# Block-diagonal attention on smaller TensorE tiles, v laid on the diagonal by DMA, and a chunk loop written out

## The chip, the cores and the metric

One core of a Trainium2 chip runs the whole program. The metric is the device time of one execution in microseconds. PE is TensorE, DVE is VectorE, ACT is ScalarE, POOL is GpSimd and SP is SyncE, which here only issues DMAs.

## The reference

8192 tokens (64 rows of 128 ids) go through one layer: an embedding with a correction by domain, attention with a residual, and an expert layer with a gate.

```python
base = emb_table[token_ids]; dom = domain_map[token_ids]     # DIM = 256, 8 domains or -1
out = base
for d in range(8):
    expanded = einsum('bsd,ed->bse', base, W_exp[d])         # 32 wide
    out = out + 0.1 * einsum('bse,de->bsd', expanded, W_proj[d]) * (dom == d)
h = out
q, k, v = heads(LN(h) @ Wq.T + bq), ...                      # 16 heads of 16
q = q / (sqrt(16) * exp(beta))
scores = q @ k.T + bias      # key seen if not later and a multiple of 4 rows away
h = h + softmax(scores) @ v @ Wo.T + bo
logits = LN(h) @ Wg + bg                                     # 8 experts
h = h + (LN(h) @ We + be) * max(softmax(logits))
```

With a distance of 4 rows, a column of 64 rows falls into four causal sequences of 16 tokens each. All sums are fp32.

## The kernel before, in words

The ids are ordered on the host so that each sequence of 16 is contiguous. 32 chunks of 256 tokens (two tiles `t` of 128 tokens) pass through a software pipeline written by hand: there are 37 steps, and in step n every engine runs its own list of stages, each for the chunk that its lag gives (`chunk_of(lag)` is chunk n - lag, lags 0 to 5). The list in each engine's `step` is the order of its instructions; nothing else schedules. Semaphores count finished stages, and every stage starts with the waits it needs. Steps 0 to 9 and 30 to 36 are written out; steps 10 to 29 are a loop on every engine of five passes with four steps each (`run_steps`, line 43 on), and semaphore values and buffer addresses in it come from registers.

One chunk takes this way. POOL gathers the embedding rows (L302) and the domain ids (L306) by indirect DMA. PE transposes the rows (`turn`, L752, with features on the partitions afterwards). Weight products of fp32 quality are three fp32r passes over a high and a low part (12 matmuls of 256 or 264 columns per product; `features_out` L763 and `tokens_out` L774). After the expert product (w_exp) DVE masks it by domain, w_proj and the residual give h1, POOL and DVE make the LayerNorm's numbers, ACT normalises (L410), PE transposes xn1 (L752), then come q, k and v.

Attention works on blocks of 32 tokens (two sequences). ACT saves k (L439), DVE multiplies it by four slot masks (`spread_k`, L629) so that of every group of four heads only one is non-zero in each copy, and ACT saves q (L451). `score_product` (L861) is called for t = 0 and t = 1 at two places of the step; each call has 16 fp32 matmuls with 64 rows, a stationary tile of 32 queries and 128 moving columns (four masked copies of 32 keys). `mask_scores`, `take_max`, POOL's `shift_scores` (L358), ACT's exponential (L471) and DVE's block transpose (`turn_probs`) follow for each t. ACT writes v straight from PSUM onto the diagonal of `v_diag` in 16 copies of 32 partitions (L463); `v_diag` was cleared at the start by DVE (L566), and holds a row of ones for the softmax's sum.
After it come the division by the sum, wo with the second residual, LayerNorm, `feed_forward` (wf: FFN and gate columns together), the gate's largest probability (`shift_gate`, L664 and L667, exponential L432) and the output, which SP stores (L286). PE's order in a step: k, w_proj, transposes of context, xn2 and base, v, domains, q, wo, w_exp, score of t = 0, transpose of xn1, wf, context, score of t = 1.

```python
for b in range(BLOCKS):                        # score_product(c, t)
    for u in range(4):
        rows = slice(64 * (u % 2), 64 * (u % 2) + 64)
        last = pe.matmul(ps_scores[t][32 * u:32 * u + 32, 4 * b:4 * b + 4, :],
                         q_t[c.par][rows, u // 2, cols],
                         k_slots[c.par][rows, u // 2, :, cols], start=True, stop=True)
```

## Time and profile before

| | |
|---|---|
| timed runs, us | 595.5, 598.19, 594.78; median 595.5 |
| span of the profiled execution, us | 592.7 |
| busy, us (share) | PE 542.9 (92%), DVE 465.9 (79%), ACT 401.8 (68%), POOL 368.2 (62%) |
| DMA | 20.08 MB moved, mean 34 GB/s |
| chain that ended last, by engine | PE 74%, DVE 11%, issue 8%, ACT 4% |

The profile is of one execution, and the page gives its time as the span from its first to its last instruction; the timed median lies 2.8 us above it. Differences are read inside the span. "Issue" is time in which an engine waited for nothing that the profile shows. L with a number is a line of the kernel. PE's clock is given as the granted share of full speed (2.4 GHz).

### The profile page before, as it was taken

Reading aid. Unit: us, or ns where it says so; the run is one execution under the profiler, and the core shown is the slowest. Engines: PE = TensorE matmul, PEld = TensorE weight load, DVE = VectorE, ACT = ScalarE, POOL = GpSimd, SP = SyncE. Lnnn points to the kernel's source line nnn. Section 1 sums busy time; section 2 is a strip of 40 time slices with the busy share of each in tenths; the row PEclk is TensorE's granted clock in tenths of the full one; section 3 lists DMA queues with packets and bytes.
Section 4 is the critical chain, followed back from the end, with each engine's and each line's share of the span. In section 5 each row is a group of like instructions: output and inputs, shape, how many; then the busy total and the mean of one; then the engine's idle time right before and its main releaser. Section 6 shows DMA issues by size and latency. Waiting matters only on the chain.

```text
span 592.7 us, 20123 instructions
## 1 busy us (share of the span) xinstructions
PE 542.9 (92%) x7370; PEld 504.3 (85%) x7370; DVE 465.9 (79%) x1120; ACT 401.8 (68%) x1066; POOL 368.2 (62%) x552
## 2 busy tenths in 40 slices
PE   2579999999999988999799997999979999999973
PEld 2468999999999978999699997999979999999863
DVE  3668879888888886888878885789858889888873
ACT  3249787777877773777767785777747877777841
POOL 5467876667766773667756665666646676644330
PEclk9799999999999997999999998999989999999998
DMA  5000001110111011010111101011100111100011
GB/s 166 18 20 21 20 20 38 38 38 29 29 38 30 27 40 35 22 37 20 39 39 37 34 24 39 20 38 37 38 22 20 37 38 38 37 20 20 19 38 35
DMA packets 20989, 20.08 MB, mean 34 GB/s; under 512 B 8740, under 2 KB 18854, under 8 KB 20902
## 3 DMA queue, kind: packets, MB, share of 16 engines
q1 hardware_dynamic: 15782, 10.36, 5.7%
q0 software_dynamic: 5120, 8.43, 5.1%
q8 instruction: 70, 1.15, 0.8%
q14 instruction: 17, 0.14, 0.1%
HBM read 10.39 MB, written 8.39 MB: 32 GB/s over the span
## 4 chain that ended last, share of the span: by engine, by line
PE 74%; DVE 11%; issue 8%; ACT 4%; POOL 2%; DMA 1%; DVEq 1%; POOLq 0%; ACTq 0%
PE ps L774 27%; PE ps L763 20%; PE ps L861 10%; PE ps L880 10%; PE ps L752 7%; ACT v_diag L463 4%; DVE ln_raw L586 2%; DVE out_sb L685 2%; DVE ctx_lo L578 2%; DVE h L612 1%; POOL base L302 1%; DVE scores L636 1%; DMA dom_int<-domain_map,id_sb 1%; DVE ln_stat L591 0%; PE ps L798 0%
## 5 line engine op out<-in xcount | busy, mean ns | idle before, releaser
L463 ACT ACTIVATE v_diag<-ps 32x128 f32<-32x128 f32 x512 | 137.2, 268 | 5.6
L358 POOL TENSOR_TENSOR shifted<-scores,score_max 128x512 f32<-128x512 f32 x64 | 67.1, 1049 | 45.1 <-DVE score_max L642 43.7
L302 POOL DMA_INDIRECT base<-emb_table,id_sb x64 | 66.4, 1038 | 30.3 <-issue 27.7
L410 ACT ACTIVATE xn<-h,ln_shift,ln_rstd 128x256 f32<-128x256 f32 x128 | 69.8, 597 | 7.8 <-POOL ln_shift L333 4.8
L306 POOL DMA_INDIRECT dom_int<-domain_map,id_sb x64 | 60.7, 949 | 19.5 <-issue 19.5
L323 POOL TENSOR_TENSOR ln_var<-ln_stat,eps 128x2 f32<-128x2 f32 x64 | 13.2, 207 | 95.2 <-DVE ln_stat L591 94.3
L880 PE MATMUL ps<-v_diag,probs_t 128*32 128x68 f32 x2048 | 70.3, 304 | 0.0
L861 PE MATMUL ps<-k_slots,q_t 64*32 64x128 f32 x2048 | 69.0, 272 | 0.1
L880 PEld LDWEIGHTS ps<-v_diag,probs_t 128*32 128x32 f32 x2048 | 60.9, 126 | 4.7 <-issue 0.3
L861 PEld LDWEIGHTS ps<-k_slots,q_t 64*32 64x32 f32 x2048 | 51.9, 106 | 11.5 <-issue 7.3
L417 ACT ACTIVATE base_hi<-ps 128x512 fp32r<-128x512 f32 x32 | 19.2, 599 | 59.5 <-PE ps L752 59.5
L422 ACT ACTIVATE expert_hi<-expert_t 128x512 fp32r<-128x512 f32 x32 | 20.2, 632 | 53.6 <-DVE expert_t L600 52.1
L763 PE MATMUL ps<-xn_hi,wk_hi 128*128 128x256 f32 x128 | 39.9, 312 | 15.4 <-issue 13.4
L629 DVE TENSOR_SCALAR k_slots<-k_t,const_sb 128x512 f32<-128x512 f32 x128 | 53.5, 482 | 0.0
L675 DVE TENSOR_REDUCE gate_sum<-gate_exp 128x2 f32<-128x16 f32 x32 | 5.4, 170 | 59.3 <-ACT gate_exp L432 59.3
L586 DVE BATCH_NORM_STATS2 ln_raw<-h 128x6 f32<-128x256 f32 x128 | 47.9, 417 | 1.2
L326 POOL TENSOR_TENSOR ln_rstd<-ln_var,minus_half 128x2 f32<-128x2 f32 x64 | 45.6, 712 | 5.0
L578 DVE TENSOR_TENSOR xn_lo<-ps,xn_hi 128x512 fp32r<-128x512 f32 x64 | 43.1, 673 | 6.8 <-ACT xn_hi L417 5.4
L342 POOL TENSOR_TENSOR expert_lo<-expert_t,expert_hi 128x512 fp32r<-128x512 f32 x32 | 41.9, 1310 | 5.2 <-ACT expert_hi L422 4.4
L649 DVE STREAM_TRANSPOSE probs_t<-probs 128x512 f32<-128x512 f32 x64 | 44.5, 698 | 0.0
L642 DVE TENSOR_REDUCE score_max<-scores 128x16 f32<-128x512 f32 x64 | 43.6, 681 | 1.1
L636 DVE TENSOR_TENSOR scores<-ps,const_sb 128x512 f32<-128x512 f32 x64 | 43.7, 682 | 0.3 <-PE ps L861 0.3
(122 smaller groups left out, 1893.3 us busy)
## 6 DMA issues: line engine op xcount, KB each, us to landing
out<-out_sb SPq DMA_DIRECT2D x32, 256.0 KB, 2.2
base<-emb_table,id_sb POOLq DMA_INDIRECT x64
dom_int<-domain_map,id_sb POOLq DMA_INDIRECT x64, 2.3
id_sb<-ids SPq DMA_DIRECT2D x32, 1.0 KB, 1.8
w_exp_sb<-w_exp SPq DMA_DIRECT2D x1, 256.0 KB, 2.8
w_proj_sb<-w_proj SPq DMA_DIRECT2D x1, 256.0 KB, 3.0
wq_sb<-wq SPq DMA_DIRECT2D x1, 256.0 KB, 2.8
wk_sb<-wk SPq DMA_DIRECT2D x1, 256.0 KB, 3.3
```

Source lines behind the costliest of these rows:

```text
L302: pool.indirect_dma_start(base[c.par][:, t, :], None, emb_table, bass.IndirectOffsetOnAxis(id_sb[c.par][:, t:t + 1], 0))\
L306: pool.indirect_dma_start(dom_int[c.par][:, t:t + 1], None, domain_map, bass.IndirectOffsetOnAxis(id_sb[c.par][:, t:t + 1], 0))\
L358: pool.tensor_tensor(shifted[t][:, :, :], scores[t][:, :, :], score_max[t][:, :].unsqueeze(2).to_broadcast([128, 16, BLOCK]), ALU.subtract ...
L410: last = act.activation(dst[p][:, t, :], src[:, t, :], ACT.Identity, scale=L["rstd"][p][:, t:t + 1], bias=L["shift"][p][:, t:t + 1])
L463: last = act.activation(v_diag[c.par][32 * u:32 * u + 32, :, b, u, 0:D_HEAD, :], ps_v[32 * b:32 * b + 32, :, 64 * u:64 * u + 64] .rearrang ...
L578: dve.tensor_tensor(lo[c.par][:, :, :], psum, hi[c.par][:, :, :].bitcast(FP32), ALU.subtract)\
L586: last = dve.bn_stats(L["raw"][p][:, t, :], src[:, t, :])
L629: last = dve.tensor_scalar(k_slots[c.par][:, :, i, :], k_t[c.par][:, :, :], slot_mask[:, i:i + 1], None, ALU.mult)
L763: last = pe.matmul(dst[:, m, :], w[:, a, m * 128:(m + 1) * 128], src[:, a, :], start=(a == 0 and n == 0), stop=(a == HALVES - 1 and n == 2))
L774: last = pe.matmul(dst[:, t, :], src[:, a, t * TILE:(t + 1) * TILE], w[:, a, :], start=(a == 0 and n == 0), stop=(a == HALVES - 1 and n == 2))
L861: last = pe.matmul(ps_scores[t][32 * u:32 * u + 32, 4 * b:4 * b + 4, :], q_t[c.par][rows, u // 2, cols], k_slots[c.par][rows, u // 2, :, c ...
L880: last = pe.matmul(ps_ctx[32 * b:32 * b + 32, t, 4 * i:4 * i + 4, :], probs_t[c.par][t][:, 4 * b + i, :], v_diag[c.par][:, t, b, :, :, i], ...
```

## The change

1. **Loop.** `run_steps` writes all 37 steps out; no registers, no branch.
2. **Scores.** One `score_product` per step with 64 matmuls on 32 x 32 tiles, 64 moving columns each (two masked copies of 32 keys). Row group r = u ^ a, column group u, PSUM bank a, for the two halves a of the features. It stands after the transposes of xn1, and `context_product` directly behind it; wf comes after both. Heads are regrouped for this by the host's order of the weights.
3. **k.** ACT writes the masked copies straight from PSUM, four activations with the mask as scale and a masked bias; `k_t` and DVE's `spread_k` are gone.
4. **v.** ACT makes one copy of v (128 x 512) into `v_sb`, which holds the ones; SP then issues 16 DMAs per chunk, each 32 partitions x 2 runs of 68 fp32, onto the diagonal. `v_diag` now has the head slot outside and the 17 elements inside. Both tiles are filled once by POOL at the start.
5. **Domain.** The gathered row is 257 wide, with the domain id as last column; the two id gathers per chunk are gone, and POOL's cast reads the row.
6. **Smaller ones.** The mask by domain is one DVE instruction for both tiles; the gate's subtraction is gone (negated maximum as the Exp's bias). The lists of DVE, ACT and POOL are in a new order: `first_residual` comes first in DVE's next step, POOL's stages come a step earlier and the gather a chunk ahead. `split_biases` moves from DVE's first step to its second.

```diff
-        v_diag = pair("v_diag", [128, 2, BLOCKS, 4, D_HEAD + 1, 4])
+        v_sb = pair("v_sb", [128, 2, 4, QUAD_HEADS, D_HEAD + 1])
+        v_diag = pair("v_diag", [128, 2, BLOCKS, 4, QUAD_HEADS, D_HEAD + 1])
...
+            def spread_v(c):
+                sp.wait_ge(v_saved, c.k + 1)
+                wait_past(sp, ctx_done, c.k - 1)
...
+                for b in range(BLOCKS):
+                    for u in range(4):
+                        sp.dma_start(v_diag[c.par][32 * u:32 * u + 32, :, b, u, :, :],
+                                     v_sb[c.par][32 * b:32 * b + 32, :, u, :, :]).then_inc(v_spread[c.par], 16)
...
+            gather(Chunk(0))
+            for p in range(2):
+                pool.memset(v_diag[p][:, :, :, :, :, :], 0.0).then_inc(v_cleared, 1)
+                pool.memset(v_sb[p][:, :, :, :, :], 1.0).then_inc(v_cleared, 1)
+            cast_domains(Chunk(0))
...
                 for a in range(HALVES):
-                    last = act.activation(k_t[c.par][:, a, :], ps_k[:, a, :], ACT.Identity,
-                                          bias=bk_sb[:, a:a + 1])
+                    for i in range(2):
+                        last = act.activation(k_slots[c.par][:, a, i, :], ps_k[:, a, :], ACT.Identity,
+                                              scale=slot_mask[:, i:i + 1], bias=k_bias[:, a, i:i + 1])
...
-                for b in range(BLOCKS):
-                    cols = slice(t * TILE + b * BLOCK, t * TILE + (b + 1) * BLOCK)
-                    for u in range(4):
-                        rows = slice(64 * (u % 2), 64 * (u % 2) + 64)
-                        last = pe.matmul(ps_scores[t][32 * u:32 * u + 32, 4 * b:4 * b + 4, :],
-                                         q_t[c.par][rows, u // 2, cols],
-                                         k_slots[c.par][rows, u // 2, :, cols], start=True, stop=True)
-                last.then_inc(scores_done[t], 1)
+                for t in range(2):
+                    for b in range(BLOCKS):
+                        cols = slice(t * TILE + b * BLOCK, t * TILE + (b + 1) * BLOCK)
+                        m = 2 * (BLOCKS * t + b)
+                        for a in range(HALVES):
+                            for u in range(4):
+                                r = u ^ a
+                                rows = slice(32 * r, 32 * r + 32)
+                                last = pe.matmul(ps_scores[a][32 * u:32 * u + 32, m:m + 2, :],
+                                                 q_t[c.par][rows, a, cols],
+                                                 k_slots[c.par][rows, a, :, cols], start=True, stop=True)
+                            if t == 1 and b == BLOCKS - 1:
+                                last.then_inc(scores_done[a], 1)
...
-                pe.wait_ge(v_saved, c.k + 1)
+                pe.wait_ge(v_spread[c.par], 256 * c.pair + 256)
...
+                            m = 2 * (BLOCKS * t + b) + i % 2
                             last = pe.matmul(ps_ctx[32 * b:32 * b + 32, t, 4 * i:4 * i + 4, :],
-                                             probs_t[c.par][t][:, 4 * b + i, :],
-                                             v_diag[c.par][:, t, b, :, :, i], start=True, stop=True)
+                                             probs_t[c.par][i // 2][:, m, :],
+                                             v_diag[c.par][:, t, b, :, i, :], start=True, stop=True)
```

PE around attention in a middle step, before (a row is a line, an instruction, its output and inputs, and its size; the last wf row stands for the end of its twelve):

```order
L763 MATMUL ps<-base_hi,w_exp_lo 128x256
L861 MATMUL ps<-k_slots,q_t 32x128 x16
L752 MATMUL ps<-const_sb,xn 128x128 x4
L76 REGISTER_ALU
L774 MATMUL ps<-wf_hi,xn_hi 128x264
...
L774 MATMUL ps<-wf_hi,xn_lo 128x264
L880 MATMUL ps<-v_diag,probs_t 32x68 x32
L861 MATMUL ps<-k_slots,q_t 32x128 x16
L763 MATMUL ps<-xn_hi,wk_hi 128x256
```

The same place now:

```order
L730 MATMUL ps<-base_hi,w_exp_lo 128x256
L719 MATMUL ps<-const_sb,xn 128x128 x4
L830 MATMUL ps<-k_slots,q_t 32x64 x64
L851 MATMUL ps<-v_diag,probs_t 32x68 x32
L741 MATMUL ps<-wf_hi,xn_hi 128x264
...
L741 MATMUL ps<-wf_hi,xn_lo 128x264
L730 MATMUL ps<-xn_hi,wk_hi 128x256
```

The second score call has gone into the first, and the first moved behind the transposes of xn1; context moved ahead of wf.

ACT's list of one step, before (xn is ACT's normalising, first for xn2 and then for xn1):

```order
L410 ACTIVATE xn<-h,ln_shift,ln_rstd 128x256 x2
L439 ACTIVATE k_t<-ps,columns_sb 128x256 x2
L415 REGISTER_ALU
L417 ACTIVATE base_hi<-ps 128x512
L417 ACTIVATE ctx_hi<-ps 128x512
L403 ACTIVATE dom_row<-ps 128x256
L417 ACTIVATE xn_hi<-ps 128x512
L471 ACTIVATE probs<-shifted 128x512 x2
L451 ACTIVATE q_t<-ps,q_bias,q_scale 128x256 x2
...
L463 ACTIVATE v_diag<-ps 32x2x64 x16
```

ACT's list now:

```order
L441 ACTIVATE k_slots<-ps,k_bias,const_sb 128x256 x4
L411 ACTIVATE ctx_hi<-ps 128x512
L411 ACTIVATE xn_hi<-ps 128x512
L411 ACTIVATE base_hi<-ps 128x512
L397 ACTIVATE dom_row<-ps 128x256
L461 ACTIVATE v_sb<-ps 128x32x16
L467 ACTIVATE probs<-shifted 128x512 x2
L404 ACTIVATE xn<-h,ln_shift,ln_rstd 128x256 x2
L451 ACTIVATE q_t<-ps,q_bias,q_scale 128x256 x2
```

The copy of v moved from the end of the step to before the exponentials; a normalising pair now stands before q. SP's list, which had one load of ids and one store per step, has the 16 transfers of v between them:

```order
L245 DMA id_sb<-ids 128x2
L271 DMA v_diag<-v_sb 32x2x68 x16
L281 DMA out<-out_sb 128x2x256
L245 DMA id_sb<-ids 128x2
L271 DMA v_diag<-v_sb 32x2x68 x16
```

The store of a chunk is issued after the v transfers of the step's chunk, whatever is ready first.

## Rows read from the trace of the kernel before

**Rows 1.** The page: the span, and each engine's busy time.

```profile
span 592.7 us, 20123 instructions
...
PE 542.9 (92%) x7370; PEld 504.3 (85%) x7370; DVE 465.9 (79%) x1120; ACT 401.8 (68%) x1066; POOL 368.2 (62%) x552
```

**Rows 2.** Busy time by stretch: stretch, length, busy of engines (instructions), clock, DMA share, GB/s.

```profile
218.21:240.84 22.63, 19.11 (x240) 18.14 (x234) 14.25 (x35) 12.35 (x33) 11.37 (x17) 0.85 0.10 27
...
300.60:316.95 16.35, 16.35 (x233) 15.41 (x232) 13.13 (x33) 12.35 (x33) 11.06 (x17) 1.00 0.07 18
```

**Rows 3.** Chain of waits, whole span: start us, length us, what.

```profile
68.92 2.11 PE ps L880 x58
...
217.22 2.12 PE ps L880 x57
...
239.85 2.15 PE ps L880 x63
...
430.40 2.15 PE ps L880 x63
...
451.71 2.12 PE ps L880 x57
...
534.68 2.09 PE ps L880 x58
```

**Rows 4.** Groups of instructions: busy us, mean ns, idle before and its releasers.

```profile
L463 ACT ACTIVATE v_diag<-ps 32x128 f32<-32x128 f32 x512 | 137.2, 268 | 5.6
...
L861 PE MATMUL ps<-k_slots,q_t 64*32 64x128 f32 x2048 | 69.0, 272 | 0.1
L358 POOL TENSOR_TENSOR shifted<-scores,score_max 128x512 f32<-128x512 f32 x64 | 67.1, 1049 | 45.1 <-DVE score_max L642 43.7 <-issue 1.3
...
L629 DVE TENSOR_SCALAR k_slots<-k_t,const_sb 128x512 f32<-128x512 f32 x128 | 53.5, 482 | 0.0
...
L763 PE MATMUL ps<-xn_hi,wk_hi 128*128 128x256 f32 x128 | 39.9, 312 | 15.4 <-issue 13.4 <-DVE xn_lo L578 2.0
...
L566 DVE MEMSET v_diag<- 128x2176 f32 x2 | 3.7, 1872 | 0.8 <-issue 0.8
```

**Rows 5.** Timeline of PE, 305 to 313: start us, length us, instructions.

```profile
306.15 0.28 PE L763 MATMUL ps<-base_hi,w_exp_lo 128*128 128x256 f32 x1
306.36 1.08 PE L861 MATMUL ps<-k_slots,q_t 64*32 64x128 f32 x32
307.37 0.66 PE L752 MATMUL ps<-const_sb,xn 128*128 128x128 f32 x4
...
309.22 0.28 PE L774 MATMUL ps<-wf_hi,xn_lo 128*128 128x264 f32 x1
309.43 2.22 PE L880 MATMUL ps<-v_diag,probs_t 128*32 128x68 f32 x64
311.58 1.08 PE L861 MATMUL ps<-k_slots,q_t 64*32 64x128 f32 x32
312.59 0.38 PE L763 MATMUL ps<-xn_hi,wk_hi 128*128 128x256 f32 x1
```

**Rows 6.** Timeline of PE, 306.30 to 306.42, then 306.43 to 306.53.

```profile
306.36 0.31 PE L861 MATMUL ps<-k_slots,q_t 64*32 64x128 f32 x4
...
306.36 0.42 PE L861 MATMUL ps<-k_slots,q_t 64*32 64x128 f32 x8
```

**Rows 7.** Timeline of ACT, 300.60 to 317.

```profile
303.97 1.02 ACT L451 ACTIVATE q_t<-ps,q_bias,q_scale 128x256 f32<-128x256 f32 x2
304.87 1.10 ACT L410 ACTIVATE xn<-h,ln_shift,ln_rstd 128x256 f32<-128x256 f32 x2
...
308.56 4.46 ACT L463 ACTIVATE v_diag<-ps 32x128 f32<-32x128 f32 x16
```

**Rows 8.** Timeline of SP, which issues DMAs, 0 to 14.

```profile
8.65 0.47 SPq L273 DMA_DIRECT2D wv_sb<-wv  x1
9.16 0.47 SPq L274 DMA_DIRECT2D wo_sb<-wo  x1
```

358 lines of the change are left out of this document (158 added, 200 removed).

## The prediction

> **What bounds the kernel now.** I read the page first: the span is 592.7 us and PE is busy for 92% of it [rows 1]. The timed median of 595.5 is 2.8 us above that span; I work with differences and take them from 595.5. Then the busy time by stretch: in the step from 300.60 to 316.95 PE is busy for all of its 16.35 us, with DVE at 13.13, ACT at 12.35 and POOL at 11.06 [rows 2]. A step costs what PE's instructions cost; the other engines have 3 to 5 us of room.
>
> The chain of waits gives the length of the steps, from one context product to the next [rows 3]. From 68.92 to 534.68 there are 27 steps. Four of them, where the loop of five passes branches back, are long: 22.63 (217.22 to 239.85, the first of the four), 19.70, 21.08 and 21.31 (430.40 to 451.71, the last), 84.72 together. The other 23 take 465.76 - 84.72 = 381.04, or 16.57 each. So the four lose 84.72 - 4 x 16.57 = 18.4 us. The first k matmul carries 13.4 us of waiting for "issue", which is those four places [rows 4]; the rest is clock: the granted clock of the first long step averages 0.85 of full speed, where other steps have 1.00 [rows 2].
>
> PE's timeline prices the attention of one step [rows 5]. From the last w_exp matmul (306.15) to the transposes (307.37) are 1.22 us, from the last wf matmul (309.22) to the first wk matmul (312.59) 3.37; less the 0.12 that each of these matmuls takes anyway, **the attention block costs 4.35 us**. In it the 64 context records start over 1.92 (2.22 less 0.30 for the last one), 32 score records over 0.81 (1.08 less 0.27 [rows 4]), twice, and each change of tile shape costs 0.20 to 0.23. (An fp32 matmul is two records, so 16 are 32 records.) The narrow stretches show that four tiles start together [rows 6]: score rounds of four follow every 0.11 (0.31 becomes 0.42), which for 128 columns is 0.85 ns per column. Context rounds of four take 1.92/15 = 0.128 for only 68 columns, 1.88 ns per column, with every fourth fp32 of v_diag as the moving operand.
>
> **The change, part by part.**
>
> *Loop written out.* The four branches go, and with them 18.4 us. Steps outside the loop show no such wait.
>
> *Scores.* 64 matmuls, 128 records, of 64 columns instead of 32 matmuls of 128. If four tiles still run together, a round takes 0.055 and 32 rounds start over 31 x 0.055 + 0.04 = 1.75 us. That is no gain on 2 x 0.81 by itself. If all eight tiles (four row groups, two heads' halves in two PSUM banks) run together it is 16 rounds, 0.88. If records can't start closer than they do on average now (four per 0.11, 27.3 ns each), it is 127 x 0.0273 = 3.47. I take 1.75: the rows show four tiles together, never eight, and four records of 0.27 [rows 4] are over in 0.31, so that they start within 0.04 and 27.3 looks like the columns' time and not the issue's.
>
> *Context.* The same 64 records, but the operand is now runs of 17 neighbours. At the score's 0.85 ns per column a round is 0.058, C = 15 x 0.058 + 0.02 = 0.89. If the layout is not what slows it, C stays 1.92; at 27.3 ns a record it is 1.72. I take 0.89, since the slow product is the one with the stride. The Trainium skill, "SBUF — State Buffer", Specifications, speaks for it: 16-byte lines need two hits each for full bandwidth, and one fp32 in four is one hit; the trace agrees in direction, 1.88 against 0.85 ns per column.
>
> New block: 0.10 + S + 0.23 + C + 0.20 = 0.53 + 1.75 + 0.89 = 3.17 us, 1.18 less; **27 x 1.18 = 31.9 us**. The step becomes 15.4.
>
> *ACT.* Off go 16 v_diag copies of 0.268 [rows 4] (4.3 us) and two k copies; on come four k copies of about 0.51 (a q pair takes 1.02 [rows 7]), one v copy of 0.6 to 1.1 and one small Exp: ACT falls to about 10. *DVE* loses four masks of 0.482 [rows 4] and the gate's subtraction: about 11.4 of 15.4. *POOL* loses two of its four gathers. All cost nothing while PE sets the step. What they cost is order: q is saved at 304.99 and the score starts at 306.36 [rows 5, 7], 1.37 to spare. In the new order the normalising pair (1.10) stands ahead of q, which leaves 0.27; and behind a late score now stand context and wf, with nothing of PE's between them. Each 0.1 late is 2.7 us. I add nothing, and keep 5 us for the range.
>
> *v by DMA.* SP issues 16 transfers per chunk, one every 0.51 [rows 8] (8.65 to 9.16), 8.2 us. Today the copies begin at 308.56 [rows 7], and that chunk's context comes a step after 309.43, at about 325. With 0.6 for the copy, the last transfer is issued at 317.4 (earlier in the new list, where the copy stands ahead of probs), which leaves it over 7 us to land; only issues of more than 0.9 us each would be late. SP's ids and stores wait behind them but have a whole step. Costs nothing.
>
> *Start and end.* The clears of v_diag go from DVE, 1.87 each [rows 4], to POOL, ahead of the first domain cast. POOL's price isn't in the trace: between DVE's 1.87 and, by POOL's 1049 ns for 512 elements [rows 4], 4.5 each. That is 4 to 9 us in the start, of which the first gather covers some; the bias split leaves the first step in exchange, and the fill's and drain's own attention blocks get shorter. I put the sum at 0, within 5 either way.
>
> Total: 595.5 - 18.4 - 31.9 = **545 us**.
>
> **The rivals.**
>
> 1. *Eight tiles at once.* S = 0.88: block 2.30, 55.4 saved, 595.5 - 18.4 - 55.4 = 522. For: the eight tiles differ in place and bank, and the first four of a block start within 0.04 us. Against: eight per 0.055 is a record every 7 ns, held for 0.9 us, four times today's pace; and at 14.5 us per step, the slack of 0.27 is gone.
>
> 2. *The layout does nothing for context.* All four context tiles read all 128 partitions, the score's only half; 4 x 68 columns per 0.128 and 2 x 128 per 0.11 are 2.1 and 2.3 columns per ns and partition, as if reading were the limit. C = 1.92: with S = 1.75 block 4.20, 573 us; with S = 0.88 block 3.33, 550 us.
>
> 3. *The pace of records is the limit (slower).* The change raises PE's attention records from 128 to 192 per step and halves the columns in most. If 27.3 ns each is a floor, S = 3.47, C = 1.72, block 5.72: 1.37 more a step, 577.1 + 37 = 614 us. It turns slower than now at a block above 4.35 + 18.4/27 = 5.03, that is (5.03 - 0.53)/190 = 23.7 ns per record; at 20 ns it is 577. For: nowhere in the trace is a pace under 27.3 held. Against: the four close starts, and that 128 and 68 columns have different paces. The Trainium skill, "TensorE: Matmul & The Clock Gate", Wait — 56ns, not 53.3ns?, speaks against this change: start to start never drops below about 25 ns, however few the columns. By that figure the estimate would be S = 3.2, C = 1.6, a block of 5.3 and 603 us. The trace doesn't contradict it, as its four per 0.11 are just above, on average.
>
> 4. *A late operand.* v over DMA, or q behind the normalising pair, makes PE wait in each step: 0.5 us would give 559.
>
> **How the numbers follow.** My forecast (four together, layout helps) 0.35; eight together 0.15; layout does nothing 0.23 (573 for 0.15, 550 for 0.08); records limited at 27 ns or near it 0.15; a pace between, 20 to 24 ns, 577 to 596, 0.07; a late operand 0.05. The range takes in all but the slow rival: from 522 less 5 to 596: 517 to 596. A measurement of this kernel can tell about 0.5%, 3 us. Slower by more: rival 3, 0.15. Within: from the pace between, 0.04. Faster: 0.81.
>
> **What would show it.** No "issue" waits of 3 us on PE and no 0.85 clock. L830's 128 records from first start to last in 1.75 us (0.88 for rival 1, near 3.5 for rival 3). L851's 64 in 0.89 (1.92 for rival 2, 1.6 to 1.75 for rival 3). Steps of 15.4 with PE at 100%. Idle PE before L830 put down to q_t, or before L851 put down to the v_diag transfer, would be rival 4. I am wrong if the block isn't near 3.2 us, or if steps are longer than PE's busy time.

## The result and the profile after

The changed kernel takes 574.6 us (median of four runs, 569.2 to 576.9) beside 595.1 for the kernel before (four runs, 594.6 to 598.2) on the same chip: ratio 0.9627, 95% interval 0.9582 to 0.9672. The prediction was 545 us: the sign is right, and of the expected 50 us only 21 came. The profiled execution took 569.2 us, its span 567.4.

The page of the changed kernel, to be read against [rows 1, 4]; first PE's share and its groups in the attention, then ACT's copies of k and the instruction queue:

```profile
span 567.4 us, 23541 instructions
...
PE 493.6 (87%) x9418; PEld 469.0 (83%) x9418; DVE 412.6 (73%) x919; ACT 323.4 (57%) x682; POOL 303.7 (54%) x492
...
q8 instruction: 76, 1.25, 0.9%
...
PE 82%; issue 9%; DVE 3%; ACT 2%; DMA 2%; POOL 1%; SPq 0%; DVEq 0%; POOLq 0%; ACTq 0%
...
L441 ACT ACTIVATE k_slots<-ps,k_bias,const_sb 128x256 f32<-128x256 f32 x128 | 61.8, 564 | 34.4 <-PE ps L730 34.4
...
L851 PE MATMUL ps<-v_diag,probs_t 128*32 128x68 f32 x2048 | 42.4, 226 | 24.5 <-issue 23.3
L830 PE MATMUL ps<-k_slots,q_t 32*32 32x64 f32 x4096 | 53.3, 224 | 11.2 <-issue 10.3
```

PE has 49 us less work (542.9 to 493.6). But its share fell from 92% to 87%, and the chain of waits has 9% of "issue": 33.6 us of PE's idle time stand ahead of records of L830 and L851, with no engine to blame. In the kernel before the only such time was at the loop's branch, ahead of wk [rows 4]; that has gone, and this has come.

Busy time by stretch: stretch, length, busy of PE, PE's weight loads, DVE, ACT, POOL (instructions), clock, DMA share, GB/s. These are two neighbouring steps, to be held against the step of [rows 2]:

```profile
251.23:265.95 14.72, 14.71 (x299) 14.27 (x302) 12.50 (x28) 9.83 (x22) 9.22 (x16) 1.00 0.23 58
265.95:282.70 16.75, 14.98 (x300) 14.36 (x302) 12.57 (x29) 10.03 (x22) 9.40 (x16) 1.00 0.19 49
```

PE's work is the same in both. The first step is 14.72 us long and all busy, which is shorter than the 15.4 predicted; the second is 2.03 longer, 1.77 of it idle. From the start of one context product to the next, the middle steps alternate between about 14.7 and 16 to 18.5 us; their mean is 16.09.

The chain of waits through one such step (start, length, what), and then PE's timeline at its end:

```profile
249.48 1.57 PE ps L830 x93
251.05 0.08 issue
251.14 1.15 PE ps L851 x64
252.29 1.66 PE ps L741 x12
...
264.29 1.56 PE ps L830 x93
265.84 0.02 issue
265.86 0.75 PE ps L851 x34
266.61 1.63 issue
268.24 0.67 PE ps L851 x30
```

```profile
264.21 1.63 PE L830 MATMUL ps<-k_slots,q_t 32*32 32x64 f32 x128
265.86 0.75 PE L851 MATMUL ps<-v_diag,probs_t 128*32 128x68 f32 x34
268.24 0.67 PE L851 MATMUL ps<-v_diag,probs_t 128*32 128x68 f32 x30 [1.63 <-issue]
```

The score's 128 records start over 1.63 less 0.22 for the last one, 1.41 us (median over the steps 1.42), which is 11.1 ns each; the 64 of context over 0.93. Then PE stops in the middle of the context product, after 34 records, for 1.63 us. No operand is waited for: all waits of the product stand ahead of its first record.

What else happens there is in the DMA queues. DMA traffic from 265.3 to 266.9 (queue, packets, MB, share):

```profile
q1 hardware_dynamic: 157, 0.03, 11.2%
q8 instruction: 1, 0.02, 5.5%
```

One packet of the queue q8 begins at 265.30 and takes 1.41 us. The queue moves 1.25 MB in 76 packets, 16 KB each. The matmul records and weight loads of PE are 2 x 9418 = 18,836 instructions, 248 for each of the 76; in the kernel before they were 2 x 7370 = 14,740 and 70 packets. I read them as PE's own program being fetched, some 250 instructions at a time. Of the 72 fetches that begin from 56.4 us, just ahead of the first context product, to 524.0, 25 are followed by such a stop, 23 of them inside the attention and 2 in wf. In all 25 PE goes on 1.19 to 1.60 us after the fetch has landed, whether the fetch took 0.88 or 1.52 us. Start to start over the stop, the 25 add up to 40.4 us. Of the 47 fetches without a stop, 41 fall among large matmuls, where PE starts 16 to 25 records until 1.2 us after the landing, and 6 where it starts 34 to 70.

With the times of b_written_out below (the kernel before with its loop written out) the 25.3 us between the two spans divide like this:

| | before | b_written_out | change |
|---|---|---|---|
| to the first context product | 54.4 | 55.4 | 56.9 |
| first to last context product | 516.9 | 492.3 | 486.8 (446.4 without the 25 stops) |
| from there to the end | 21.4 | 21.4 | 23.7 |

The loop's writing out gave 23.6 us, the shorter steps gave 45.9, the stops took 40.4 of it back, and start and end cost 3.9. Part of these 3.9 may be clock: up to the first context product the granted clock averages 0.91, beside 0.97 in b_written_out, and from the last one on 0.72 beside 0.90; how much it cost isn't shown.

### The profile page after: what moved, and what is told of

Its sections match the earlier page's. It is cut to its first block, busy times and chain, and to the rows that moved or that the text cites. A ratio compares the mean times of both kernels' runs of the same rounds, so it can differ in the third digit from the quotient of the medians.

```text
span 567.4 us, 23541 instructions
## 1 busy us (share of the span) xinstructions
PE 493.6 (87%) x9418; PEld 469.0 (83%) x9418; DVE 412.6 (73%) x919; ACT 323.4 (57%) x682; POOL 303.7 (54%) x492
## 3 DMA queue, kind: packets, MB, share of 16 engines
q8 instruction: 76, 1.25, 0.9%
## 4 chain that ended last, share of the span: by engine, by line
PE 82%; issue 9%; DVE 3%; ACT 2%; DMA 2%; POOL 1%; SPq 0%; DVEq 0%; POOLq 0%; ACTq 0%
PE ps L741 32%; PE ps L730 23%; PE ps L719 10%; PE ps L830 9%; PE ps L851 7%; DMA wf_sb<-wg 1%; ACT xn L404 1%; PE ps L765 1%; DMA base<-table,id_sb 1%; DVE ln_raw L575 0%; POOL ln_rstd L315 0%; DVE h L608 0%; ACT q_t L451 0%; ACT probs L467 0%; DMA id_sb<-ids 0%
## 5 line engine op out<-in xcount | busy, mean ns | idle before, releaser
L441 ACT ACTIVATE k_slots<-ps,k_bias,const_sb 128x256 f32<-128x256 f32 x128 | 61.8, 564 | 34.4 <-PE ps L730 34.4
L296 POOL DMA_INDIRECT base<-table,id_sb x64 | 63.7, 995 | 28.8 <-issue 26.3
L851 PE MATMUL ps<-v_diag,probs_t 128*32 128x68 f32 x2048 | 42.4, 226 | 24.5 <-issue 23.3
L830 PE MATMUL ps<-k_slots,q_t 32*32 32x64 f32 x4096 | 53.3, 224 | 11.2 <-issue 10.3
L830 PEld LDWEIGHTS ps<-k_slots,q_t 32*32 32x32 f32 x4096 | 46.1, 103 | 18.5 <-issue 16.2
L851 PEld LDWEIGHTS ps<-v_diag,probs_t 128*32 128x32 f32 x2048 | 35.1, 110 | 31.4 <-issue 31.1
L411 ACT ACTIVATE xn_hi<-ps 128x512 fp32r<-128x512 f32 x64 | 38.3, 598 | 30.7 <-PE ps L719 30.7
L340 POOL TENSOR_TENSOR h_bo<-h,bo_sb 128x512 f32<-128x512 f32 x32 | 41.4, 1294 | 6.1 <-ACT bo_sb L421 5.5
L719 PE MATMUL ps<-const_sb,xn 128*128 128x128 f32 x256 | 39.0, 275 | 5.3 <-ACT xn L404 3.0
L741 PE MATMUL ps<-wf_hi,xn_hi 128*128 128x264 f32 x128 | 40.9, 320 | 1.6 <-DVE xn_lo L567 1.4
L741 PE MATMUL ps<-wf_lo,xn_hi 128*128 128x264 f32 x128 | 37.6, 294 | 1.6 <-issue 1.6
```

The costliest lines, as they stand in the source:

```text
L296: pool.indirect_dma_start(base[c.par][:, t, :].bitcast(INT32), None, table, bass.IndirectOffsetOnAxis(id_sb[c.par][:, t:t + 1], 0))\
L441: last = act.activation(k_slots[c.par][:, a, i, :], ps_k[:, a, :], ACT.Identity, scale=slot_mask[:, i:i + 1], bias=k_bias[:, a, i:i + 1])
L719: last = pe.transpose(dst[:, a, t * TILE:(t + 1) * TILE], src[:, t, a * 128:(a + 1) * 128], ident)
L741: last = pe.matmul(dst[:, t, :], src[:, a, t * TILE:(t + 1) * TILE], w[:, a, :], start=(a == 0 and n == 0), stop=(a == HALVES - 1 and n == 2))
L830: last = pe.matmul(ps_scores[a][32 * u:32 * u + 32, m:m + 2, :], q_t[c.par][rows, a, cols], k_slots[c.par][rows, a, :, cols], start=True, ...
L851: last = pe.matmul(ps_ctx[32 * b:32 * b + 32, t, 4 * i:4 * i + 4, :], probs_t[c.par][i // 2][:, m, :], v_diag[c.par][:, t, b, :, i, :], st ...
```

## The experiments

Ratios are to the kernel before, timed on the same chip beside each kernel. "Stops" are the places between the fourth and the 29th context product where more than 0.5 us lie between the starts of two neighbouring PE records and no operand is waited for. Their length is counted from start to start; in the change they are 19, 30.8 us together.

### What each part is worth: the loop, the layout, the transfers, the order

**b_written_out**: the kernel before, with its loop written out and nothing else.

```diff
-    for n in range(LOOP_FROM):
-        peeled(n)
-    with engine.Fori(0, (LOOP_TO - LOOP_FROM) // 4) as j:
-        for s in range(4):
-            step(lambda lag: Chunk(LOOP_FROM + s - lag, j))
-    for n in range(LOOP_TO, N_CHUNK + LAST_LAG):
+    for n in range(N_CHUNK + LAST_LAG):
         peeled(n)
```

> The kernel before with only the chunk loop written out. Supply theory (PE stalls in the change because its 384 attention instructions in a row outrun the fetch of the next 16 KB of instructions, which takes about 2.5 us from its start until PE goes on; before had 192, in three pieces over more time): no issue gap over 0.9 us in the middle of the program, the four of 3.1 to 3.5 us gone, steps of 16.57, and 595 - 18.4 = 577 us (575 to 579). Rival (any written-out program starves PE now and then): the same gaps of 1.3 to 2 us in most steps as in the change, 595 or more.

Measured: 573.2 us, ratio 0.9602 (0.9564 to 0.9641). Its interval holds 0.9627, the ratio of the whole change: the two kernels can't be told apart, so all the rest of the change together brought no measurable gain. PE's timeline (start, length, line, records):

```profile
249.57 2.16 PE L875 MATMUL ps<-v_diag,probs_t 128*32 128x68 f32 x64
251.66 1.08 PE L856 MATMUL ps<-k_slots,q_t 64*32 64x128 f32 x32
...
265.91 2.22 PE L875 MATMUL ps<-v_diag,probs_t 128*32 128x68 f32 x64
```

Every step is 16.34 us and there are no stops, although q8 fetches here too, 60 times. So fetches as such cost nothing. The steps are also 0.28 shorter than the median step of the kernel with the loop (16.62), and 0.23 shorter than the 16.57 expected, which is why the time is below the expected 575 to 579.

**b_out_v_contiguous**: the same, and v_diag with the slot outside the 17 elements, still copied by ACT.

```diff
-        v_diag = pair("v_diag", [128, 2, BLOCKS, 4, D_HEAD + 1, 4])
+        v_diag = pair("v_diag", [128, 2, BLOCKS, 4, 4, D_HEAD + 1])
...
-                                             v_diag[c.par][:, t, b, :, :, i], start=True, stop=True)
+                                             v_diag[c.par][:, t, b, :, i, :], start=True, stop=True)
```

> The kernel before, written out, and v_diag with the head slot outside and the 17 elements inside, written by ACT as before; scores, k and everything else as before. Layout theory: context's 64 records start over 0.93 us instead of 1.92, 0.98 us less a step, 577 - 27 = 550 us; supply theory adds that context and the second score call are now 192 instructions in 1.9 us, so a gap of about 1 us may show in some steps, 550 to 565. Rival (context became fast for another reason, as the order or the tiles before it): 1.92 as before and 577.

Measured: 570.0 us, ratio 0.9540 (0.9506 to 0.9573). PE's timeline and the busy time of a step:

```profile
247.42 1.16 PE L875 MATMUL ps<-v_diag,probs_t 128*32 128x68 f32 x64
...
257.63 0.39 PE L769 MATMUL ps<-wo_hi,ctx_hi 128*128 128x256 f32 x1 [0.40 <-DVE ctx_lo L573]
...
263.73 1.16 PE L875 MATMUL ps<-v_diag,probs_t 128*32 128x68 f32 x64
```

```profile
247.42:263.73 16.31, 15.79 (x231) 14.57 (x230) 13.90 (x35) 12.29 (x34) 11.76 (x18) 1.00 0.12 35
```

The product itself halves, from 1.86 to 0.93, so the stride was what slowed it. The step hardly moves, 16.34 to 16.31, and the 550 to 565 us expected were missed: PE now waits at wo for DVE's ctx_lo in each step, and a little before the transposes of context. The page shows what the steps hang on, in its chain by engine and by line:

```profile
PE 29%; DVE 25%; ACT 21%; issue 18%; POOL 3%; DMA 2%; DVEq 1%; SPq 0%; POOLq 0%
ACT v_diag L458 19%; PE ps L769 11%; PE ps L758 9%; PE ps L856 5%; DVE out_sb L680 4%; DVE ln_raw L581 4%; PE ps L747 4%; DVE scores L631 3%; DVE ctx_lo L573 3%; DVE h L607 3%; DVE prob_inv L650 2%; ACT gate_exp L427 1%; DVE gate_sum L670 1%; DMA wf_sb<-wg 1%; POOL base L297 1%
```

In b_written_out PE has 89% of this chain and v_diag 1%. Here the chain of a step runs through ACT's 16 copies of v, then the gate's exponential, DVE's list down to ctx_lo, and back to PE. With PE at 16.3 this chain was just as long, so the layout alone can't be cashed. The change takes the 16 copies off ACT and the masks off DVE; which of the two makes the room wasn't tested alone, but the largest piece of the chain is ACT's copies.

**a_no_v_transfer**: the change, with SP laying out v for the first two chunks only.

```diff
-                if (c := chunk_of(2)) is not None:
+                if (c := chunk_of(2)) is not None and c.k < 2:
                     spread_v(c)
...
-                pe.wait_ge(v_spread[c.par], 256 * c.pair + 256)
+                pe.wait_ge(v_spread[c.par], 256)
```

> The changed kernel, but the 16 transfers of v onto the diagonal are made for the first two chunks alone (the attention of all later chunks works on the v of chunk 0 or 1). Supply theory: the gaps in PE's attention block stay as they are (about 25 of them, 1.3 to 2.1 us each, 40 us together), 574 us within 4. Rival (the small v packets delay the instruction fetches, which share the DMA engines): fetches take under 0.95 us, gaps shrink by more than half, 535 to 555 us.

ACT's wait ahead of its copy of v is held at the first transfers in the same way. Measured: 569.0 us, ratio 0.9505 (0.9462 to 0.9548). PE's timeline:

```profile
264.23 1.48 PE L830 MATMUL ps<-k_slots,q_t 32*32 32x64 f32 x128
265.77 0.75 PE L851 MATMUL ps<-v_diag,probs_t 128*32 128x68 f32 x34
268.01 0.67 PE L851 MATMUL ps<-v_diag,probs_t 128*32 128x68 f32 x30 [1.48 <-issue]
```

The stops stay: 19, 32.1 us, the one shown at the same record as in the change. That the transfers crowd out the instruction fetches falls as a cause. They do have a price: without them the score's records start over 1.26 us instead of 1.42, 0.16 a step or 5 us in 32.

**a_wf_between**: the change, with wf between the two attention products.

```diff
                 if (c := chunk_of(2)) is not None:
                     score_product(c)
-                if (c := chunk_of(3)) is not None:
-                    context_product(c)
                 if (c := chunk_of(5)) is not None:
                     feed_forward(c)
+                if (c := chunk_of(3)) is not None:
+                    context_product(c)
```

> The changed kernel with wf moved between score and context on PE, so 256 instructions in 1.42 us, then 24 in 1.5 us, then 128 in 0.93 us. Supply theory: the fetch has 1.5 us more before the context product; idle for issue falls from about 40 us to 15 to 25, 550 to 562 us. Contention theory: no difference, 574. If a late operand had caused part of the loss, the gaps would move to where it is waited for.

Measured: 554.5 us, ratio 0.9293 (0.9242 to 0.9344). Groups of PE:

```profile
L830 PE MATMUL ps<-k_slots,q_t 32*32 32x64 f32 x4096 | 52.9, 223 | 7.0 <-issue 6.0 <-DVE h L608 1.0
L851 PE MATMUL ps<-v_diag,probs_t 128*32 128x68 f32 x2048 | 43.1, 231 | 4.5 <-issue 4.1
```

The same instructions, the same bytes and the same 76 fetches, in another order, and 20 us less: 10 stops, 11.8 us. What costs is that the 192 records stand in one run, 384 instructions in 2.6 us.

### Whether eight tiles run together, and how short the runs must be

**a_four_tiles**: the loop over the halves `a` outermost, so that eight neighbouring records name only four tiles.

```diff
-                for t in range(2):
-                    for b in range(BLOCKS):
-                        cols = slice(t * TILE + b * BLOCK, t * TILE + (b + 1) * BLOCK)
-                        m = 2 * (BLOCKS * t + b)
-                        for a in range(HALVES):
+                for a in range(HALVES):
+                    for t in range(2):
+                        for b in range(BLOCKS):
+                            cols = slice(t * TILE + b * BLOCK, t * TILE + (b + 1) * BLOCK)
+                            m = 2 * (BLOCKS * t + b)
```

> The changed kernel with the score loop reordered: all matmuls of half a = 0 (four tiles of the array), then all of a = 1 (the other four). Theory that eight tiles ran together in the change: now four do, each with 64 columns at 0.85 ns, so the score's 128 records take at least 1.75 us from first start to last, where they took 1.42. Rival (1.42 is a pace of issue, 11 ns a record, whatever the tiles): 1.42 as before. Supply theory for the time: 0.33 us more in a step, but the fetch has that much longer, so the gaps get shorter by about as much where there is one; 574 to 579 us.

Measured: 571.1 us, ratio 0.9563 (0.9498 to 0.9628). PE's timeline:

```profile
247.22 1.94 PE L830 MATMUL ps<-k_slots,q_t 32*32 32x64 f32 x128
```

The records start over 1.66 to 1.73 instead of 1.42 us. At the 1.67 of most steps that is 13.1 ns each, four in 0.053, which is what 64 columns take at the 0.85 ns per column of [rows 6]. So in the change more than four tiles do run together, and something else than the columns holds them at 11.1 ns. (The four neighbouring tiles of this run also write one PSUM bank, where those of the change alternate between two; the two causes aren't separated.) The score is 8 us longer over 32 steps, yet the total isn't (the intervals overlap). The stops are 19 as before, and 27.8 us, 3.0 less. Counted from the first to the last context product, as in the table above, they are 6.3 less; so the longer score is in the main paid by shorter stops, as the expectation had it.

**a_half_columns**: a_wf_between with 32 columns per score matmul instead of 64.

```diff
-                                last = pe.matmul(ps_scores[a][32 * u:32 * u + 32, m:m + 2, :],
+                                last = pe.matmul(ps_scores[a][32 * u:32 * u + 32, m:m + 1, :],
                                                  q_t[c.par][rows, a, cols],
-                                                 k_slots[c.par][rows, a, :, cols], start=True, stop=True)
+                                                 k_slots[c.par][rows, a, 0:1, cols], start=True, stop=True)
```

> The kernel with wf between score and context, and each score matmul with 32 moving columns instead of 64: the scores of every second head are left out. If columns set the score's 1.42 us, it falls to about 0.7 to 0.9. If the pace of records does (11.1 ns each), it stays at 1.3 to 1.42 us, and the time at 554.

Measured: 557.7 us (two runs), ratio 0.9323 (0.9283 to 0.9362), beside 0.9293 (0.9242 to 0.9344) for its base. PE's timeline:

```profile
242.80 1.55 PE L830 MATMUL ps<-k_slots,q_t 32*32 32x32 f32 x128
```

Half the columns, and the records start over 1.35 instead of 1.42. The limit here is a pace of records, 10 to 11 ns for each with its weight load, and not the columns. Narrower matmuls would gain almost nothing; only fewer of them would.

**a_halves**: the score product called once per tile `t`, wf between the two calls: score, wf, score, context. **a_half_first**: the same with the first call ahead of the transposes of xn1.

```diff
+                if (c := chunk_of(2)) is not None:
+                    score_product(c, 0)
                 if (c := chunk_of(1)) is not None:
                     turn_xn1(c)
+                if (c := chunk_of(5)) is not None:
+                    feed_forward(c)
                 if (c := chunk_of(2)) is not None:
-                    score_product(c)
+                    score_product(c, 1)
                 if (c := chunk_of(3)) is not None:
                     context_product(c)
-                if (c := chunk_of(5)) is not None:
-                    feed_forward(c)
```

> The changed kernel with PE's order first half of the scores, wf, second half, context: 128 instructions in 0.7 us, 24 in 1.5, then 256 in 1.7. Supply theory: the longest run without a large matmul is 256 instructions, as with wf between score and context, so the gaps are about as many and as long as there, 550 to 560 us. If 128 in a row were already too many, it would be no better than the change, 574.

> The kernel with the scores in two halves around wf, but the first half now ahead of the transposes of xn1: 0.6 us more of large matmuls between the two dense pieces. Supply theory: the gaps that fall on the first half shrink, those on the second half and context stay: 545 to 551 us, where 550.4 was measured. If q_t is late there, PE waits for ACT instead, 555.

Measured: a_halves 550.4 us, ratio 0.9203 (0.9173 to 0.9233), with 7 stops, 4.5 us. a_half_first **546.5 us, ratio 0.9149 (0.9099 to 0.9199)**, with 3 stops, 2.6 us, the fastest of all kernels here. Groups of PE in a_half_first, and its timeline:

```profile
L831 PE MATMUL ps<-k_slots,q_t 32*32 32x64 f32 x4096 | 55.6, 222 | 4.0 <-ACT q_t L451 1.9 <-issue 1.3 <-DVE h L608 0.9
...
L852 PE MATMUL ps<-v_diag,probs_t 128*32 128x68 f32 x2048 | 39.6, 223 | 4.3 <-issue 3.2
```

```profile
251.70 0.85 PE L831 MATMUL ps<-k_slots,q_t 32*32 32x64 f32 x64
252.48 0.66 PE L719 MATMUL ps<-const_sb,xn 128*128 128x128 f32 x4
...
254.56 0.85 PE L831 MATMUL ps<-k_slots,q_t 32*32 32x64 f32 x64
255.44 1.16 PE L852 MATMUL ps<-v_diag,probs_t 128*32 128x68 f32 x64
```

The first 64 score records have wf and the transposes, 2 us, behind them before the other 128 come. Issue time in the attention falls from 33.6 to 4.5 us, and the fetches are still 76. The longest run is 128 records in a_halves as in a_wf_between, and yet the stops are 4.5 us instead of 11.8, against the expectation: the longest run alone doesn't set them. The median step is 15.13, 0.4 longer than 14.72; PE changes the tile shape twice more in it, at 0.20 to 0.23 each.

**a_spread**: three runs of 64 records with 1.4 to 2.1 us between them, for which the context product goes a step later and ACT's, DVE's and POOL's lists are reordered. **a_spread2**: that, with ACT's k copies behind base_hi and DVE's statistics of h1 later. PE's list (the other engines' lists are left out here):

```diff
-                if (c := chunk_of(2)) is not None:
-                    k_product(c)
                 if (c := chunk_of(1)) is not None:
...
                 if (c := chunk_of(4)) is not None:
+                    context_product(c)
+                if (c := chunk_of(2)) is not None:
+                    k_product(c)
+                if (c := chunk_of(4)) is not None:
                     turn_context(c)
...
+                if (c := chunk_of(2)) is not None:
+                    score_product(c, 0)
                 if (c := chunk_of(1)) is not None:
                     turn_xn1(c)
...
                 if (c := chunk_of(5)) is not None:
                     feed_forward(c)
+                if (c := chunk_of(2)) is not None:
+                    score_product(c, 1)
```

> The changed kernel with its 384 attention instructions in three pieces of 128, with 1.4 to 2.1 us of large matmuls between any two: PE's order is w_exp, first half of the scores, transposes of xn1, wf, second half of the scores, w_proj, context, k; DVE, ACT and POOL lists follow that (q before the normalising of xn1, expert_lo before the second LayerNorm's numbers, the gate's maximum before the score masks). Supply theory: no issue gap over 0.5 us in the middle of the program, steps of 14.8 to 15.1 us, 538 to 546 us, which would be the fastest. Rival (16 KB must come anyway, and a step with 720 instructions pays for its fetches wherever they stand): 554 as with wf between. Risk: a wait for q_t, expert_lo or the masks takes the gap's place; it would show as PE's idle time with a releaser.

> The kernel with three separate pieces of 128, with ACT's and DVE's lists changed so that the low part of base is saved sooner: ACT saves k behind the three high parts, DVE takes the first LayerNorm's statistics behind the three low parts. In that kernel each step waited 0.39 us between q and wo, for the saving of base (a shared PSUM bank). Expected: that wait goes, steps of 15.3 instead of 15.69, 549 to 552 us. If a wait of the same size turns up elsewhere (xn1, q_t), it is the chain through DVE that holds the step, and the time stays at 561.

Measured: a_spread 561.2 us, ratio 0.9364 (0.9322 to 0.9406); a_spread2 567.7 us, 0.9504 (0.9452 to 0.9555). PE's timeline of a_spread:

```profile
257.67 0.36 PE L742 MATMUL ps<-wo_hi,ctx_hi 128*128 128x256 f32 x1 [0.23 <-DVE base_lo L567]
260.66 0.85 PE L832 MATMUL ps<-k_slots,q_t 32*32 32x64 f32 x64
```

a_spread has no stop at all in the middle, the strongest form of the cure, and constant steps of 15.69. It loses by what it took to get there: PE waits for base_lo in each step, there are more changes of tile shape, and the first context product starts at 62.9 instead of 56.9. In a_spread2 the wait for base_lo is gone as meant, but the groups of PE show 5.8 us of "issue" ahead of score records in short pieces, the steps are 15.8 to 15.9, and the first context product starts at 66.9. Those short waits, 0.2 to 0.3 us (0.5 from start to start), stand at the same place in most steps, within the first half of the scores ahead of its 55th to 57th record, and at no fixed distance from a fetch (from 0.7 us before one lands to 9.2 after). So they aren't the stops of the change; what they are stays open. Both kernels missed what was expected of them (538 to 546 and 549 to 552).

### What the smaller tiles buy, and what they cost

**a_rows64**: the change, but scores on 64 x 32 tiles as in the kernel before (64 records a step, not 128), for which ACT writes eight masked copies of k instead of four. **a_rows64_wf**: the same with wf between. **a_rows64_base_first**: with ACT's k copies behind base_hi.

```diff
-                    for i in range(2):
+                    for i in range(4):
                         last = act.activation(k_slots[c.par][:, a, i, :], ps_k[:, a, :], ACT.Identity,
...
-                        for a in range(HALVES):
-                            for u in range(4):
-                                r = u ^ a
-                                rows = slice(32 * r, 32 * r + 32)
-                                last = pe.matmul(ps_scores[a][32 * u:32 * u + 32, m:m + 2, :],
...
+                        for u in range(4):
+                            rows = slice(64 * (u % 2), 64 * (u % 2) + 64)
+                            last = pe.matmul(ps_scores[t][32 * u:32 * u + 32, 4 * b:4 * b + 4, :],
```

> The changed kernel with the score tiles of before: 32 matmuls with 64 rows and 128 moving columns (k in four masked copies, eight ACT activations a chunk instead of four), in one call, directly before context; everything else of the change stays. PE's own time per step should be 14.72 + (1.73 - 1.42) = 15.0 us, ACT's 9.9 + 2. Supply theory: the attention has 256 instructions over 2.8 us instead of 384 over 2.5, so the gaps nearly vanish (under 10 us together) and the time is 546 to 555 us, some 20 better than the change: then the smaller tiles alone cost the change what the layout brought. Rival (the gaps come with any context product in 0.93 us): 575 or more.

> The same with wf between score and context, so that no 2.5 us hold more than about 160 instructions. Supply theory: no gap over 0.5 us in the middle of the program, steps of 15.1 to 15.2 us, 542 to 549 us. If it stays above 552, the step is held by something other than PE's own time and its instructions (ACT with its eight k copies would be the first to look at).

> The kernel with the old score tiles in the change's order (64 rows, eight k activations), with ACT's k copies moved behind the saving of the high part of base. In that kernel the issue gaps were gone, and in each step wo waited 0.66 us (0.85 between starts) for the low part of base instead. Expected if that wait is ACT's list alone: it goes, steps fall from 15.9 to 15.05 us, 565.8 - 27 x 0.85 = 543 us (541 to 549), which would say that 64-row tiles do as well as 32-row tiles with fewer instructions. If the wait only moves (to q_t or xn1, behind the same eight activations), 555 to 566: then ACT's room is what 32-row tiles buy.

Measured: a_rows64 565.8 us, ratio 0.9466 (0.9416 to 0.9516); a_rows64_wf 567.6 us, 0.9502 (0.9451 to 0.9554); a_rows64_base_first 643.2 us, 1.0781 (1.0724 to 1.0838). PE's timeline and groups of a_rows64:

```profile
256.03 0.36 PE L741 MATMUL ps<-wo_hi,ctx_hi 128*128 128x256 f32 x1 [0.68 <-DVE base_lo L567]
...
259.48 1.95 PE L827 MATMUL ps<-k_slots,q_t 64*32 64x128 f32 x64
261.36 1.16 PE L846 MATMUL ps<-v_diag,probs_t 128*32 128x68 f32 x64
```

```profile
L741 PE MATMUL ps<-wo_hi,ctx_hi 128*128 128x256 f32 x128 | 38.8, 303 | 22.1 <-DVE base_lo L567 18.7 <-DVE ctx_lo L567 3.4
L846 PE MATMUL ps<-v_diag,probs_t 128*32 128x68 f32 x2048 | 38.3, 223 | 2.2 <-issue 1.5 <-DMA v_diag<-v_sb 0.5
```

With 128 instead of 192 records in the run, and 60 fetches, issue time is down from 33.6 to 1.5 us. Steps are 15.9: the score's records start over 1.68, and PE waits 0.68 for base_lo, which stands behind ACT's eight k copies. That wait was not in the expectations, and both a_rows64 (546 to 555) and a_rows64_wf (542 to 549) came out above them. As ordered in the change, then, the old tiles are the faster ones (0.9466 beside 0.9627, and the intervals are apart). Putting wf between does nothing for them, since there is one stop of 0.9 us to take away; the gain of a_wf_between isn't a gain of that place as such.

The waits of PE in a_rows64_base_first (what for, us in total, times, longest):

```profile
PE ps L720 <- ACT q_t L451: 80.4, 31, 3.8
```

Moving the copies out of base_hi's way makes q late in each step, by 2.6 us on average, far more than its expectation allowed; the granted clock falls with it, to 0.94 on average. In neither of the two places tried does ACT's list hold four more copies without PE waiting. That is what the 32-row tiles buy, beside 0.26 us of PE time a step (1.42 for 1.68): four copies fewer on ACT.

**a_strided**: the change with the head slot innermost in v_sb and v_diag, as before; ACT then copies v in two pieces.

```diff
-        v_sb = pair("v_sb", [128, 2, 4, QUAD_HEADS, D_HEAD + 1])
-        v_diag = pair("v_diag", [128, 2, BLOCKS, 4, QUAD_HEADS, D_HEAD + 1])
+        v_sb = pair("v_sb", [128, 2, 4, D_HEAD + 1, QUAD_HEADS])
+        v_diag = pair("v_diag", [128, 2, BLOCKS, 4, D_HEAD + 1, QUAD_HEADS])
...
-                                             v_diag[c.par][:, t, b, :, i, :], start=True, stop=True)
+                                             v_diag[c.par][:, t, b, :, :, i], start=True, stop=True)
```

> The changed kernel with the head slot innermost again in v_sb and v_diag, so context's moving operand is every fourth fp32 as before (ACT saves v in two activations instead of one); nothing else undone. Layout theory: context's 64 records take 1.86 to 1.92 us again where no gap falls into them, and PE's own time per step is 14.72 + 0.98 = 15.7 us. Supply theory: the slower context leaves the fetch 1 us more, so the gaps lose about as much as the layout costs wherever there was one: 27 x 0.98 = 26 us more own time, 15 to 25 us less idle for issue, 575 to 586 us in all. Rival (gaps come from the number of instructions alone): 574.6 + 26 = 601.

Measured: 604.9 us (nine runs, 600.7 to 610.6), ratio 1.0137 (1.0098 to 1.0176). Groups of PE:

```profile
L854 PE MATMUL ps<-v_diag,probs_t 128*32 128x68 f32 x2048 | 76.6, 304 | 15.5 <-issue 14.7
...
L722 PE MATMUL ps<-const_sb,xn 128*128 128x128 f32 x256 | 39.8, 279 | 13.6 <-ACT q_t L451 10.2 <-ACT xn L404 3.4
```

The whole change without its layout comes out 1.4% above the kernel before, and outside the 575 to 586 that my theory expected of it; the rival's 601, with the stops left as they are, is nearer. The product is 0.93 longer, 29.9 us in 32; issue time falls from 33.6 to 23.5, less than I had reckoned with; and a wait for q of 10.2 us has come (8 more than the 2.2 of the change). ACT's split copy of v, ahead of q in its list, would explain it, but wasn't tried alone. The sum of the three, 28, is near the 30.3 measured.

## Why the prediction was right or wrong

**The loop: right, and too small.** 18.4 us were forecast, 23.8 measured (ratio 0.9602 of 597.4). The difference is that the steps inside the loop were also longer, 16.6 against 16.34 written out; I had taken their length as the work's own. At a branch PE's timeline of the kernel before has this:

```profile
223.87 0.55 PE L763 MATMUL ps<-xn_hi,wk_hi 128*128 128x256 f32 x1 [3.52 <-issue]
```

The queue q8 has two fetches there, at 219.00 and 220.59, and the second lands at 221.99. It is so at all four branches, and nowhere else in that kernel are two fetches less than 2 us apart; PE goes on 1.70 to 1.88 us after the second has landed. The waits of the loop were thus waits for program too. The Trainium skill, "Runtime: NRT & Kernel Launch", Instruction fetch mechanics, says that a taken branch out of the fetched pages forces a fetch before work goes on and that kernels do better unrolled; the trace agrees, with these fetches and the run's 4%.

**The context product: right.** 0.89 forecast, 0.93 measured, and 1.87 with the stride in the same kernel. Rival 2 is out.

**The score product: wrong in mechanism, near in size.** I took four tiles at a time and 1.75. More than four run together, as rival 1 had it, but held by the pace of records: 1.42, between the forecast and rival 1's 0.88. a_four_tiles shows the four-tile time (1.67) and a_half_columns the floor (1.35). Rival 3 is out: its floor of 27.3 ns per record is 11.1 here, and the bound of 23.7 from which the change would have been slower isn't near. The rule of about 25 ns start to start that the prediction took from the Trainium skill ("TensorE: Matmul & The Clock Gate", Wait — 56ns, not 53.3ns?) doesn't hold for records on different tiles of the array; the trace decides against it.

**The block and the step: forecast 3.17 and 15.4.** The block is 2.83 (0.10 + 1.42 + 0.23 + 0.93 + 0.15), and a step that isn't stopped takes 14.72, all PE, as "PE sets the step" said. Of the 0.68 below the forecast 0.34 is the block and 0.23 what the loop had added to the steps that I started from; 0.1 has no name.

**The step of the prediction that failed** is one that isn't in it. I counted the added 64 score records by the time that their columns take and wrote the rest off under "all cost nothing while PE sets the step" and "Steps of 15.4 with PE at 100%". 64 records are 128 instructions, and the change also puts all 384 of the attention in one run, which PE goes through faster than its program comes in. I read no view of the instruction queue of the kernel before. With that kernel's order its 256 instructions of attention stand in two pieces, 64 and 192, with the transposes and wf between, and b_written_out shows no stop in 60 fetches; nor does b_out_v_contiguous, where PE goes through the 192 in 2.1 us. The price was 40.4 us start to start, more than the 31.9 of the block. The signs named in the text as those that would make it wrong were the right ones: steps are longer than PE's busy time, and "issue" waits are there.

What is shown of this, and what isn't: that the stops follow the fetches is shown in all 25 places, as is that the order of the same instructions removes nearly all of them (a_wf_between, a_halves, a_half_first, a_spread), that fewer records do too (a_rows64), and that neither the v transfers nor an operand makes them. Not shown is what sets PE's reserve when a fetch begins. In the change a stop comes after 23 to 71 records since the fetch's start; in a_half_first up to 131 records start between a fetch's start and 1.2 us after its landing without a stop. So it isn't a fixed count from there. That a long run first eats up a lead that the large matmuls had let build up would fit, but I made no run that measures the lead.

**v by DMA: right that it isn't late, wrong that it costs nothing.** Each issue takes longer than the 0.51 I took from plain loads [rows 8]; SP's timeline of the change:

```profile
260.49 11.77 SPq L271 DMA_DIRECT2D v_diag<-v_sb  x16
```

That is 0.74 each, under the 0.9 from which it would have been late. The price is the 0.16 a step on the score's records, 5 us.

**ACT, DVE and POOL** were forecast at 10, 11.4 and less than 11.06 a step and are at 9.83, 12.50 and 9.22. DVE's miss of 1.1 cost nothing. That all this would "cost nothing while PE sets the step" was half the truth: the cuts are what lets PE have its shorter step. b_out_v_contiguous, which has the fast context without them and ACT's copies of v as the largest piece of its chain, stays at 16.31, and a_rows64, with four more copies on ACT, at 15.9. The 0.27 of slack before q held.

**Start and end: 0 within 5**, measured +2.5 and +2.3.

**The range and the chances.** 574.6 lies inside 517 to 596, but through no case in the list: the nearest, the layout that does nothing at 573, has another mechanism. The forecast without the missing term would have been low: 592.7 - 23.6 - 45.9 + 3.9 = 527 of span, where the 545 stand for 542. So the predicted 545 erred twice in opposite directions: 15 us that the loop and the shorter steps gave beyond the forecast, less start and end, and 40 that the stops took. That the measured time came within 30 us of the forecast is in part luck.

## What to carry to other kernels

Small matmuls on separate array tiles start every 10 to 11 ns, so count them as instructions too: compare how many stand in one run with what the instruction queue delivers (here some 250 at a time, about 1 us to move and 1.2 to 1.6 more until they run), and put large matmuls between runs of them. Splitting the 192 records of attention into 64 and 128 by moving two calls made the kernel 5% faster (0.9149 against 0.9627) with no instruction changed. And a product made faster is worth its time only where the engines that feed the next one have room: measure the parts of a change alone and together, since the layout was worth about 3 us in the written-out kernel before, hardly clear of the noise, and 30 in the changed one.

## What the runs showed of the hardware

- PE can run out of program. A fetch of 16 KB takes 0.88 to 1.52 us, and PE goes on 1.19 to 1.60 after it has landed. The Trainium skill, "Runtime: NRT & Kernel Launch", Instruction fetch mechanics, has the blocks of 256 instructions, and calls the cost of passing from one to the next mostly hidden. In the written-out kernel before it was (60 fetches, no stop); in the change it was 40 us. At each of the kernel before's four branches two fetches follow each other and PE waits 3.1 to 3.5 us.
- Records on different 32 x 32 tiles start every 11.1 ns over a run of 128 (9.9 without the v transfers), 13.1 if eight neighbours name only four tiles, 14.8 for 128 x 32 tiles with 68 columns. With half the columns it is 10.6: below 64 columns next to nothing is gained.
- A moving operand of every fourth fp32 takes twice the time of neighbouring ones: 1.86 against 0.93 us for the same 64 records.
- 16 DMAs a step from SBUF to SBUF, in runs of 272 bytes, slow the score's records by 0.16 us in 1.42, though they touch no operand of these (a_no_v_transfer).
